# Eight-core attention and expert kernel: expert weights rounded one step earlier, engine orders laid anew, five x16 buffers

## The chip, the cores and the metric

The kernel runs on the 8 cores of one Trainium2 chip, each with TensorE (PE), VectorE (DVE), ScalarE (ACT), GpSimd (POOL) and the queue of SyncE (SP). The metric is the device time of the slowest core in microseconds. No core talks to another.

## What is computed

Two layers, each a gated cross attention and a gated mixture of experts, over `x` and a context of 128 batches x 64 tokens x 128 features (8192 tokens, 16 heads of 8). The first attention is what the change touches:

```python
q = (queries @ Wq + bq).reshape(N, L, H, D)      # queries: layernorm of x
k = (keys @ Wk + bk).reshape(N, S, H, D)         # keys, values: the context
v = (values @ Wv + bv).reshape(N, S, H, D)
sm = jnp.einsum('nlhd,nshd->nlhs', q, k) / math.sqrt(D)
sm = jax.nn.softmax(sm, axis=1)                  # over the queries l, within a batch
attn = jnp.einsum('nlhs,nshd->nlhd', sm, v).reshape(N, L, H * D)
x = x + jnp.tanh(g_xattn[0]) * (attn @ Wo + bo)
```

The first mixture picks the 2 x 8192 best of all (expert, token) scores, so every core needs the scores of all tokens; the rest (eight experts, a second attention by correlation, 32 small experts in the second layer) each core computes for its own 1024 tokens.

## The kernel before, in words

`attention` runs over all 8192 tokens on every core, in 16 groups of 512 tokens (index i or j), each of four tiles of 128 tokens (index t; n = 4i + t counts the tiles). Every engine has its queue written out by one and the same loop, `steps(body)`: for i from -4 to 17 and t from 0 to 3 it calls `body(i, t, n)`, whose `if` lines say which piece of which group or tile this engine issues in this step. "(i, t)" below means this step. An engine runs its queue strictly in the order written; semaphores hold it where it needs another engine's result.

Pieces per group j: `x_high` (ACT, line 354, rounds x to float16), `x_low` (POOL, 450, the rest), `c_high` and `c_low` the same for the context (359, 455); `centre` (PE, 229), `square` (ACT, 364), `variance` (PE, 234), `logarithm` and `root` (ACT, 368, 372); `q_proj` and `k_proj` (PE, 214 to 216), `q_scale` (DVE, 509), `q_high`, `k_high` (ACT, 377, 382), `q_low`, `k_low` (DVE, 513, 518), `v_proj` (PE, 255), `v_evac` (ACT, 391). Then SyncE's `stack(j)`: it waits for `k_low(j)` and `q_low(j)`, writes both to DRAM (`qk_scratch`, line 180, two DMAs), waits until they have landed, and reads them back in a layout with stacked heads: twelve DMAs into QM (189) and three into KS (192).

Pieces per tile n: `score` (PE, 270), `peaks` (DVE, 523, maximum over the queries), `shift` (PE, 280, subtracts it), `exps` (ACT, 399), `halves` (POOL, 462, adds the two halves), `sums` (DVE, 529), `inverse` (DVE, 535), `scale_v` (POOL, 471), `pv` (PE, 296), `o_high` (ACT, 409), `o_low` (DVE, 541), `x1` (PE, 308 to 315), `see` (DVE, 545), `logits` (ACT, 403). The scores have two banks, so score n waits for the exponential of tile n - 2.

Beside this, the attention block prepares the weights of later stages. SyncE loads chunk i of the second layer's expert weights (`raw(i)`, nine chunks, line 204) in its body i, for i from 0 to 8, behind `stack(i + 1)` and the loads of x and context for group i + 3; ACT rounds a chunk (`WFH`, line 427) and POOL takes the rest (`WFL`, line 483). In groups 10 to 12 it loads three experts of the first layer (`WR`, line 207), of which ACT and POOL split two (`WH`, line 431, `WL`, line 488). XRING is the number of x16 buffers; `x_high(j)` waits until `x1` has read the one that it writes over.

SyncE's body, which the change leaves as it is:

```python
if has(i + 1):
    stack(i + 1)
if 2 <= i + 3 < G:
    load_x(i + 3)
    load_ctx(i + 3)
...
if 0 <= i < len(chunks):
    need(sp, wf_lo, i - 1)
    nc.sync.dma_start(raw(i), ins["experts1"][:, chunks[i]]).then_inc(raw_loaded[i % 2], 16)
```

Of the kernel before, what the change touches and what calls it, by code (L numbers as in the profile page):

```python
# [28 lines left out]
WC0 = F0 + FC * D  # L29
RC0 = WC0 + FC + 1  # L30
KTOP = 2 * T
ERING, ZRING, VRING, XRING = 4, 2, 3, 4
HB = H // 2
XC = D + E0
OC = 128
# [50 lines left out]
def has(j):  # L86

    return 0 <= j < G
# [8 lines left out]
def attention(nc, sem, P, W, xg, cg, X, SC, STATS, WR, WH, WL, WFH, WFL, ins, scratch):  # L97


    with ExitStack() as ctx:  # L100
# [40 lines left out]
        FIRST = len(chunks) + 1  # L141
# [12 lines left out]
        def tile(n):  # L154
            return 0 <= n < TILES
# [54 lines left out]
        def _(pe):  # L210
# [114 lines left out]
            def body(i, t, n):  # L325
                if t == 2 and has(i + 2):
                    q_proj(i + 2)
                if tile(n + 1):
                    score(n + 1)
                if t == 1 and has(i + 2):  # L330
                    variance(i + 2)
                if t == 3 and has(i + 2):
                    v_proj(i + 2)
                if tile(n - 4):
                    x1(n - 4)
                if tile(n - 3):
                    pv(n - 3)
                if t == 0 and has(i + 2):
                    centre(i + 2)
                if t == 2 and has(i + 2):  # L340
                    k_proj(i + 2)
                if tile(n + 1):
                    shift(n + 1)
                if t == 0 and OWN <= i - 2 < G:
                    own_x1(i - 2)

            steps(body)

        @block.scalar
        def _(act):  # L350
            def x_high(j):
                act.wait_ge(x_loaded[j % 2], 16 * (j // 2 + 1))
                need(act, x1_done, TPG * (j - XRING + 1))
                nc.scalar.activation(x16[:, j % XRING, 0], xg[:, j % 2, :], ACT.Copy).then_inc(x_hi, 1)  # L354

            def c_high(j):
                act.wait_ge(c_loaded[j % 2], 16 * (j // 2 + 1))
                need(act, v_done, j - 1)
                nc.scalar.activation(c16[:, j % 2, 0], cg[:, j % 2, :], ACT.Copy).then_inc(c_hi, 1)

            def square(j):
                act.wait_ge(centred, j + 1)
                need(act, q_lo, j)
                nc.scalar.activation(sq[:], BQ, ACT.Square).then_inc(squared, 1)

            def logarithm(j):
                act.wait_ge(var, j + 1)
                nc.scalar.activation(sq[:], BQ, ACT.Ln, bias=W["eps"][:, 0:1]).then_inc(log, 1)

            def root(j):  # L370
                act.wait_ge(log, j + 1)
                nc.scalar.activation(sq[:], sq[:], ACT.Exp, scale=-0.5).then_inc(rstd, 1)

            def q_high(j):
                act.wait_ge(q_scaled, j + 1)
                need(act, qk_stored, 32 * j)
                nc.scalar.activation(qk16[:, 0, 0], sq[:], ACT.Identity, bias=W["bq"][:, 0:1]).then_inc(q_hi, 1)

            def k_high(j):
                act.wait_ge(k_done, j + 1)  # L380
                need(act, qk_stored, 32 * j)
                nc.scalar.activation(qk16[:, 1, 0], BK, ACT.Identity, bias=W["bk"][:, 0:1]).then_inc(k_hi, 1)

            def v_evac(j):
                act.wait_ge(v_done, j + 1)
                need(act, v_scaled, TPG * (j - VRING + 1))
                if j == 0:
                    act.wait_ge(zeroed, 2)
                for hh in range(2):
                    rows = slice(64 * hh, 64 * hh + 64)  # L390
                    nc.scalar.activation(v32[rows, j % VRING, :, :, hh, :],
                                         BK[rows].rearrange("p (b h d) -> p b h d", b=NBG, d=DH), ACT.Copy,
                                         scale=1.0 / WSCALE).then_inc(v_out, 1)

            def exps(n):
                s = S[n % 2].rearrange("p u (h l) -> p (u h) l", l=L)
                act.wait_ge(shifted, n + 1)
                need(act, pv_done, n - ERING + 1)
                nc.scalar.activation(ES[:, n % ERING], s, ACT.Exp, scale=DH ** -0.5 / WSCALE ** 2).then_inc(exped, 1)  # L399

            def logits(n):
                act.wait_ge(x1_seen, n + 1)
                nc.scalar.activation(SC[:, :, n], BX[n % 2][:, 128:XC], ACT.Copy).then_inc(x1_logits, 1)

            def o_high(n):
                j, t = n // TPG, n % TPG
                act.wait_ge(pv_done, n + 1)
                need(act, x1_done, n - TPG)
                nc.scalar.activation(OH[:, j % 2, 128 * t:128 * t + 128], BO[n % 2], ACT.Copy).then_inc(o_hi, 1)

            def body(i, t, n):
                if t == 0 and has(i + 2):
                    x_high(i + 2)
                if t == 3 and has(i + 2):
                    q_high(i + 2)
                if t == 1 and has(i + 2):
                    c_high(i + 2)
                if t == 3 and has(i + 2):
                    k_high(i + 2)
                if tile(n - 4):  # L420
                    o_high(n - 4)
                if t == 1 and has(i + 2):
                    square(i + 2)
                k = i - 1
                if t == 3 and 0 <= k < len(chunks):
                    act.wait_ge(raw_loaded[k % 2], 16 * (k // 2 + 1))
                    nc.scalar.activation(WFH[:, chunks[k]], raw(k), ACT.Copy).then_inc(wf_hi, 1)  # L427
                q = i - FIRST - 2
                if t == 3 and 0 <= q < 2:
                    act.wait_ge(w_loaded[q], 16)  # L430
                    nc.scalar.activation(WH[:, q], WR[:, q, 0:WC0], ACT.Copy).then_inc(w_hi, 1)
                if t == 2 and has(i + 1):
                    v_evac(i + 1)
                if tile(n - 5):
                    logits(n - 5)
                if tile(n):
                    exps(n)
                if t == 1 and has(i + 2):
                    logarithm(i + 2)
                if t == 1 and has(i + 2):  # L440
                    root(i + 2)

            nc.scalar.preload_act_table_set(TABLES)
            steps(body)

        @block.gpsimd
        def _(pool):
# [27 lines left out]
                                            [128, HB, 2, 2 * DH]), ALU.mult).then_inc(v_scaled, 1)  # L475

            def body(i, t, n):
                if t == 2 and has(i + 2):
                    c_low(i + 2)
                k = i - 1  # L480
                if t == 2 and 0 <= k < len(chunks):
                    pool.wait_ge(wf_hi, k + 1)
                    nc.gpsimd.tensor_tensor(WFL[:, chunks[k]], raw(k), WFH[:, chunks[k]].bitcast(F32),  # L483
                                            ALU.subtract).then_inc(wf_lo, 1)
                q = i - FIRST - 2
                if t == 2 and 0 <= q < 2:
                    pool.wait_ge(w_hi, q + 1)
                    nc.gpsimd.tensor_tensor(WL[:, q], WR[:, q, 0:WC0], WH[:, q],
                                            ALU.subtract).then_inc(w_lo, 1)
                if tile(n):  # L490
                    halves(n)
                if t == 3 and has(i + 3):
                    x_low(i + 3)
                if tile(n - 1):
                    scale_v(n - 1)

            steps(body)

# [1 line left out]
        def _(dve):  # L500
# [52 lines left out]
            def body(i, t, n):  # L553
                if t == 3 and has(i + 2):
                    q_low(i + 2)
                if t == 3 and has(i + 2):
                    k_low(i + 2)
                if tile(n - 5):
                    see(n - 5)
                if tile(n - 2):  # L560
                    inverse(n - 2)
                if tile(n - 4):
                    o_low(n - 4)
                if t == 2 and has(i + 2):
                    q_scale(i + 2)
                if tile(n + 1):
                    peaks(n + 1)
                if tile(n - 1):
                    sums(n - 1)
                if t == 1 and i == 1:  # L570
                    dve.wait_ge(own_loaded, 16)
                    nc.vector.tensor_scalar(X[:], X[:], W["bo"][:, 0:1], None, ALU.add).then_inc(own_biased, 1)
                    dve.wait_ge(own_biased, 1)
                if t == 0 and OWN <= i - 2 < G:
                    own_result(i - 2)
# [1283 lines left out]
```

## Time and profile before

| | us |
|---|---|
| runs: median (lowest to highest of 3) | 577.41 (576.17 to 577.85) |
| the profiled execution, slowest core | 575.37 |
| its span, first to last instruction (core 5) | 573.8 |
| spans of the other cores | 558.7 to 571.2 |
| attention with what prepares it, from the start of the span | about 286 to 293 |

All rows are of core 5, the slowest. A line such as L427 is the source line, "SPq" the queue of DMA issues, and a bracket behind a row tells how long the engine stood idle before it and what ended that. Of engine busy times the page gives PE 440.2 us, DVE 412.6, ACT 348.3, POOL 325.6.

### The profile page before, as it was taken

The numbers are of one execution on the slowest core, as the hardware profiler recorded it, in microseconds if no ns is written. First come the engines' busy times: TensorE is split into PE (matmuls) and PEld (weight loads), VectorE is DVE, ScalarE is ACT, GpSimd is POOL, SyncE is SP. The second block draws the span as 40 slices with busy tenths as digits, with TensorE's granted clock in tenths as the row PEclk, the third lists the DMA queues.
The fourth block names the chain that finished last, engine by engine and source line by source line (L and its number), as shares of the span: only waits on it lengthen the run. The fifth ranks groups of instructions, "written<-read, shape, count | busy, mean of one in ns | idle before, by whom it ended". The sixth has DMA issues, their size and how long they took to land. (4 is left out here: it accounts for less than half of the span.)

```text
span 573.8 us, 13587 instructions; the slowest of 8 cores (558.7 to 573.8 us)
## 1 busy us (share of the span) xinstructions
PE 440.2 (77%) x5193; PEld 253.6 (44%) x5193; DVE 412.6 (72%) x824; ACT 348.3 (61%) x631; POOL 325.6 (57%) x317
## 2 busy tenths in 40 slices
PE   1547888888888899697777889899656288589986
PEld 1223545555555555454433334434223146367763
DVE  5726767777777688577738989984996408658876
ACT  3236767777777677574338978989842236244453
POOL 2105567777777677566514756765772005359862
PEclk9978989999999899798868989999986678799999
DMA  4145435445554455532000111115221010089600
GB/s 106 35 131 181 121 110 160 135 145 160 159 155 134 135 163 156 165 96 58 2 23 0 38 37 38 39 37 171 88 73 39 1 20 1 9 187 230 171 18 19
DMA packets 40736, 53.72 MB, mean 94 GB/s; under 512 B 6320, under 2 KB 28704, under 8 KB 40672
## 3 DMA queue, kind: packets, MB, share of 16 engines
q1 hardware_dynamic: 40672, 52.86, 32.2%
q8 instruction: 41, 0.67, 0.5%
q14 instruction: 23, 0.19, 0.1%
HBM read 43.76 MB, written 9.08 MB: 92 GB/s over the span
## 5 line engine op out<-in xcount | busy, mean ns | idle before, releaser
L523 DVE TENSOR_REDUCE mx<-P 128x16 bf16<-128x1024 f32 x64 | 78.0, 1220 | 37.8 <-PE P L270 37.7
L462 POOL TENSOR_TENSOR zh<-ES 128x512 f32<-128x512 f32 x64 | 81.6, 1275 | 14.8 <-ACT ES L399 14.5
L858 POOL TENSOR_TENSOR HL<-HS,HH 128x1024 f16<-128x1024 f32 (+1 forms) x30 | 56.4, 1882 | 29.4 <-ACT HH L820 29.4
L399 ACT ACTIVATE ES<-P 128x1024 f32<-128x1024 f32 x64 | 65.5, 1023 | 4.6 <-PE P L280 4.5
L270 PE MATMUL P<-QM,KS 96*64 96x256 f16 x512 | 43.1, 294 | 26.0 <-DMA KS<-qk_scratch 25.9
L1483 POOL TENSOR_TENSOR f_ac<-f_au,CB 128x512 f32<-128x512 f32 x32 | 46.7, 1483 | 23.4 <-DMA CB<-c_dram 16.2
L471 POOL TENSOR_TENSOR VV<-v,rz 128x256 f32<-128x256 f32 x64 | 39.8, 622 | 22.9 <-DVE rz L535 18.7
L820 ACT ACTIVATE HH<-P,WR 128x512 f16<-128x512 f32 x72 | 52.2, 725 | 0.0
L819 ACT ACTIVATE HS<-P,WR 128x512 f32<-128x512 f32 x72 | 51.7, 719 | 0.5 <-PE P L725 0.5
L529 DVE TENSOR_REDUCE zz<-zh 128x16 f32<-128x512 f32 x64 | 43.3, 677 | 12.0 <-POOL zh L462 12.0
L270 PEld LDWEIGHTS P<-QM,KS 96*64 96x64 f16 x512 | 24.3, 114 | 56.0 <-DMA KS<-qk_scratch 33.3
L296 PE MATMUL P<-ES,VV 128*32 128x64 f32 x2048 | 44.0, 228 | 0.5 <-issue 0.5
L1584 DVE TENSOR_TENSOR f_hl<-f_ac,f_hh 128x512 fp32r<-128x512 f32 x32 | 36.6, 1159 | 10.3 <-ACT f_hh L1432 10.3
L280 PE MATMUL P<-mx,w_minus 128*128 128x512 bf16 x128 | 39.9, 394 | 2.3 <-DVE mx L523 2.3
L450 POOL TENSOR_TENSOR x<-xg,x 128x512 f16<-128x512 f32 x16 | 18.6, 1159 | 38.4 <-ACT x L354 38.4
L1424 ACT ACTIVATE f_silu<-P 128x512 f32<-128x512 f32 x34 | 20.4, 599 | 30.0 <-PE P L1359 28.6
L741 PE MATMUL P<-HH,WH 128*128 128x512 f16 x72 | 28.5, 395 | 11.8 <-DVE HL L950 11.8
L296 PEld LDWEIGHTS P<-ES,VV 128*32 128x32 f32 x2048 | 33.2, 114 | 8.0 <-issue 1.3
L725 PE MATMUL P<-XH,WH 128*128 128x512 f16 x72 | 28.6, 397 | 5.1 <-POOL XL L869 4.3
L483 POOL TENSOR_TENSOR WFL<-WR,WFH 128x768 fp32r<-128x768 f32 (+1 forms) x9 | 15.6, 1734 | 28.0 <-ACT WFH L427 28.0
L924 DVE TENSOR_SCALAR_CACHE_REDUCE cmp_<-SC,trial 128x512 f32<-128x512 f32 x45 | 31.2, 743 | 0.0
L1359 PE MATMUL P<-e_XH,WFH 128*128 128x512 f32 x68 | 29.0, 426 | 2.3 <-ACT f_silu L1424 2.3
(326 smaller groups left out, 1325.6 us busy)
## 6 DMA issues: line engine op xcount, KB each, us to landing
qk_scratch<-qk SPq DMA_DIRECT2D x32, 256.0 KB, 3.8
CB<-c_dram SPq DMA_DIRECT2D x32, 256.0 KB, 7.8
QM<-qk_scratch SPq DMA_DIRECT2D x192, 32.0 KB
KS<-qk_scratch SPq DMA_DIRECT2D x48, 128.0 KB
WR<-in_experts SPq DMA_DIRECT2D x9, 514.5 KB, 3.7
xg<-in_xT SPq DMA_DIRECT2D x16, 256.0 KB, 3.4
cg<-in_ctxT SPq DMA_DIRECT2D x16, 256.0 KB, 4.2
WR<-in_experts SPq DMA_DIRECT2D x8, 384.0 KB, 5.0
```

Source lines behind the costliest of these rows:

```text
L270: last = nc.tensor.matmul(S[n % 2][64 * hh:64 * hh + 64, u, 256 * half:256 * half + 256], KS[:, p, g, c0:c0 + 64], QM[:, p, g, :, c0:c0 + 64],
L280: last = nc.tensor.matmul(S[n % 2][:, u, :].rearrange("p (h l) -> p h l", l=L), W["minus"][:], mx[:, n % 2, HB * u:HB * u + HB].unsqueeze( ...
L296: last = nc.tensor.matmul(BO[b][32 * jq:32 * jq + 32, L * u:L * u + L], VV[:, b, u, jq, hg:hg + 2].rearrange("p g e d -> p (g e d)"), ES[: ...
L399: nc.scalar.activation(ES[:, n % ERING], s, ACT.Exp, scale=DH ** -0.5 / WSCALE ** 2).then_inc(exped, 1)
L462: nc.gpsimd.tensor_tensor(zh[:, n % ZRING], e[:, :, 0:L // 2], e[:, :, L // 2:L], ALU.add).then_inc(halved, 1)
L471: nc.gpsimd.tensor_tensor(VV[:, b, :, :, 0:3:2].rearrange("p u q g e d -> p (u q) g (e d)"), v32[:, j % VRING, 2 * t:2 * t + 2].rearrange( ...
L523: nc.vector.tensor_reduce(mx[:, n % 2], S[n % 2].rearrange("p u (h l) -> p (u h) l", l=L), AX.X, ALU.max).then_inc(maxed, 1)
L529: nc.vector.tensor_reduce(zz[:, b], zh[:, n % ZRING], AX.X, ALU.add).then_inc(summed, 1)
L819: nc.scalar.activation(HS[:, u, c, :], P[:, c, :], ACT.Gelu_apprx_tanh, bias=bias).then_inc(gelu_done, 1)
L820: nc.scalar.activation(HH[:, u, c, :], P[:, c, :], ACT.Gelu_apprx_tanh, bias=bias).then_inc(act_hi, 1)
L858: nc.gpsimd.tensor_tensor(HL[:, n % 2, hs], HS[:, n % 2, hs], HH[:, n % 2, hs], ALU.subtract).then_inc(low_back, 1)
L1483: nc.gpsimd.tensor_tensor(ac[:, n % RC, :], au[:, n % RA, :], CB[:, m % RB, k % CQ, :], ALU.mult).then_inc(weighted, 1)
```

## The change

Five edits in `attention`; the instructions stay the same in number and kind.

- XRING from 4 to 5.
- ACT rounds chunk k = i in (i, 3) in place of chunk i - 1, and the first layer's expert q = i - FIRST - 1 in place of i - FIRST - 2 (FIRST is 10). POOL's subtraction of both stays at (i, 2), now behind `halves`.
- ACT's order in a step: `v_evac` from t = 2 to t = 1 and to the front, `square` ahead of `o_high`, `c_high` from t = 1 to t = 0.
- PE: `k_proj` ahead of `pv`, `x1` behind `pv` and `centre`. DVE: `inverse` ahead of `see`, `sums(n - 1)` ahead of `o_low` and `peaks(n + 1)`.
- POOL: `x_low(i + 2)` at t = 0 in place of `x_low(i + 3)` at t = 3, `scale_v(n - 2)` at the front of a step in place of `scale_v(n - 1)` at its end, `c_low` from t = 2 to t = 1 and to the end.

```diff
@@ -29,7 +29,7 @@
 WC0 = F0 + FC * D
 RC0 = WC0 + FC + 1
 KTOP = 2 * T
-ERING, ZRING, VRING, XRING = 4, 2, 3, 4
+ERING, ZRING, VRING, XRING = 4, 2, 3, 5
 HB = H // 2
 XC = D + E0
 OC = 128
@@ -327,18 +327,18 @@
                     q_proj(i + 2)
                 if tile(n + 1):
                     score(n + 1)
+                if t == 2 and has(i + 2):
+                    k_proj(i + 2)
                 if t == 1 and has(i + 2):
                     variance(i + 2)
                 if t == 3 and has(i + 2):
                     v_proj(i + 2)
-                if tile(n - 4):
-                    x1(n - 4)
                 if tile(n - 3):
                     pv(n - 3)
                 if t == 0 and has(i + 2):
                     centre(i + 2)
-                if t == 2 and has(i + 2):
-                    k_proj(i + 2)
+                if tile(n - 4):
+                    x1(n - 4)
                 if tile(n + 1):
                     shift(n + 1)
                 if t == 0 and OWN <= i - 2 < G:
@@ -409,28 +409,28 @@
                 nc.scalar.activation(OH[:, j % 2, 128 * t:128 * t + 128], BO[n % 2], ACT.Copy).then_inc(o_hi, 1)
 
             def body(i, t, n):
+                if t == 3 and has(i + 2):
+                    q_high(i + 2)
+                if t == 1 and has(i + 1):
+                    v_evac(i + 1)
                 if t == 0 and has(i + 2):
                     x_high(i + 2)
-                if t == 3 and has(i + 2):
-                    q_high(i + 2)
                 if t == 1 and has(i + 2):
-                    c_high(i + 2)
+                    square(i + 2)
                 if t == 3 and has(i + 2):
                     k_high(i + 2)
                 if tile(n - 4):
                     o_high(n - 4)
-                if t == 1 and has(i + 2):
-                    square(i + 2)
-                k = i - 1
+                k = i
                 if t == 3 and 0 <= k < len(chunks):
                     act.wait_ge(raw_loaded[k % 2], 16 * (k // 2 + 1))
                     nc.scalar.activation(WFH[:, chunks[k]], raw(k), ACT.Copy).then_inc(wf_hi, 1)
-                q = i - FIRST - 2
+                q = i - FIRST - 1
                 if t == 3 and 0 <= q < 2:
                     act.wait_ge(w_loaded[q], 16)
                     nc.scalar.activation(WH[:, q], WR[:, q, 0:WC0], ACT.Copy).then_inc(w_hi, 1)
-                if t == 2 and has(i + 1):
-                    v_evac(i + 1)
+                if t == 0 and has(i + 2):
+                    c_high(i + 2)
                 if tile(n - 5):
                     logits(n - 5)
                 if tile(n):
@@ -475,8 +475,12 @@
                                             [128, HB, 2, 2 * DH]), ALU.mult).then_inc(v_scaled, 1)
 
             def body(i, t, n):
-                if t == 2 and has(i + 2):
-                    c_low(i + 2)
+                if t == 0 and has(i + 2):
+                    x_low(i + 2)
+                if tile(n - 2):
+                    scale_v(n - 2)
+                if tile(n):
+                    halves(n)
                 k = i - 1
                 if t == 2 and 0 <= k < len(chunks):
                     pool.wait_ge(wf_hi, k + 1)
@@ -487,12 +491,8 @@
                     pool.wait_ge(w_hi, q + 1)
                     nc.gpsimd.tensor_tensor(WL[:, q], WR[:, q, 0:WC0], WH[:, q],
                                             ALU.subtract).then_inc(w_lo, 1)
-                if tile(n):
-                    halves(n)
-                if t == 3 and has(i + 3):
-                    x_low(i + 3)
-                if tile(n - 1):
-                    scale_v(n - 1)
+                if t == 1 and has(i + 2):
+                    c_low(i + 2)
 
             steps(body)
 
@@ -555,18 +555,18 @@
                     q_low(i + 2)
                 if t == 3 and has(i + 2):
                     k_low(i + 2)
+                if tile(n - 2):
+                    inverse(n - 2)
                 if tile(n - 5):
                     see(n - 5)
-                if tile(n - 2):
-                    inverse(n - 2)
+                if tile(n - 1):
+                    sums(n - 1)
                 if tile(n - 4):
                     o_low(n - 4)
                 if t == 2 and has(i + 2):
                     q_scale(i + 2)
                 if tile(n + 1):
                     peaks(n + 1)
-                if tile(n - 1):
-                    sums(n - 1)
                 if t == 1 and i == 1:
                     dve.wait_ge(own_loaded, 16)
                     nc.vector.tensor_scalar(X[:], X[:], W["bo"][:, 0:1], None, ALU.add).then_inc(own_biased, 1)
```

## Rows read from the trace of the kernel before

**Rows 1.** The page: the head and its first part, busy us of each engine.

```profile
span 573.8 us, 13587 instructions; the slowest of 8 cores (558.7 to 573.8 us)
PE 440.2 (77%) x5193; PEld 253.6 (44%) x5193; DVE 412.6 (72%) x824; ACT 348.3 (61%) x631; POOL 325.6 (57%) x317
```

**Rows 2.** Busy time by stretch: length, PE, PEld, DVE, ACT, POOL, granted clock, DMA share, GB/s.

```profile
102.00:192.00 90.00, 75.24 (x1612) 45.84 (x1612) 68.24 (x139) 66.75 (x133) 68.36 (x67) 1.00 0.48 144
...
286.00:574.00 288.00, 221.44 (x947) 122.91 (x947) 211.05 (x427) 169.03 (x283) 150.95 (x139) 0.90 0.23 62
```

**Rows 3.** Waits from 100 to 192 us: us in total, times, longest.

```profile
POOL WFL L483 <- ACT WFH L427: 22.1, 7, 3.2
DVE zz L529 <- POOL zh L462: 9.0, 6, 1.7
...
ACT x L354 <- PE P L315: 4.7, 6, 1.6
```

**Rows 4.** SyncE's DMA issues in order of time: start, us of issue, line, count.

```profile
117.18 0.89 SPq L180 DMA_DIRECT2D qk_scratch<-qk  x2
...
131.29 0.42 SPq L204 DMA_DIRECT2D WR<-in_experts  x1
132.17 0.89 SPq L180 DMA_DIRECT2D qk_scratch<-qk  x2
...
145.14 0.42 SPq L204 DMA_DIRECT2D WR<-in_experts  x1
147.20 0.89 SPq L180 DMA_DIRECT2D qk_scratch<-qk  x2
...
159.54 0.42 SPq L204 DMA_DIRECT2D WR<-in_experts  x1
...
192.18 0.89 SPq L180 DMA_DIRECT2D qk_scratch<-qk  x2
```

**Rows 5.** TensorE in order of time: scores 4i+1 and 4i+2 of groups 5 and 11.

```profile
120.08 0.63 PE L270 MATMUL P<-QM,KS 96*64 96x256 f16 x8
...
124.37 0.63 PE L270 MATMUL P<-QM,KS 96*64 96x256 f16 x8
...
211.71 0.63 PE L270 MATMUL P<-QM,KS 96*64 96x256 f16 x8
...
214.31 0.63 PE L270 MATMUL P<-QM,KS 96*64 96x256 f16 x8
```

**Rows 6.** ScalarE, GpSimd and VectorE in order of time, groups 5 and 11.

```profile
131.36 0.84 ACT L427 ACTIVATE WFH<-WR 128x768 fp32r<-128x768 f32 x1
...
132.40 1.02 ACT L399 ACTIVATE ES<-P 128x1024 f32<-128x1024 f32 x1
...
213.17 1.26 POOL L462 TENSOR_TENSOR zh<-ES 128x512 f32<-128x512 f32 x1
...
218.78 1.21 DVE L523 TENSOR_REDUCE mx<-P 128x16 bf16<-128x1024 f32 x1
219.91 0.68 DVE L529 TENSOR_REDUCE zz<-zh 128x16 f32<-128x512 f32 x1
...
221.57 0.74 DVE L518 SCALAR_TENSOR_TENSOR qk<-P,w_bk,qk 128x512 f16<-128x512 f32 x1
```

**Rows 7.** The nine loads of line 204, from issue to landing.

```profile
DMA to landing us min/median/max: 3.8/4.8/7.1
```

**Rows 8.** End of the block: SyncE and TensorE in order of time; GpSimd's wait there.

```profile
220.52 0.42 SPq L207 DMA_DIRECT2D WR<-in_experts  x1
...
229.33 5.57 SPq L189 DMA_DIRECT2D QM<-qk_scratch  x12
...
254.84 0.89 SPq L180 DMA_DIRECT2D qk_scratch<-qk  x2
...
238.80 1.06 PE L270 MATMUL P<-QM,KS 96*64 96x256 f16 x8 [4.35 <-DMA KS<-qk_scratch]
...
POOL WL L488 <- ACT WH L431: 6.8, 2, 3.4
```

## The prediction, made before the changed kernel was run

> **What bounds the kernel now.** I read the page first: no engine is full over the span of 573.8 us, TensorE is busiest with 77% [rows 1]. Only the attention block is touched by the change, so I read the busy time by stage: from 102 to 192 us, where six groups of four tiles run, TensorE is busy 75.2 of 90 us, VectorE 68.2, ScalarE 66.8, GpSimd 68.4, all at granted clock 1.00 [rows 2]. So the order of the queues and the waits bound it, not an engine. Third, the waits of that stretch: GpSimd's `WFL` waited 22.1 us in 7 groups for ScalarE's `WFH`, 3.2 us each; VectorE's `sums` waited 9.0 us for GpSimd's `halves` [rows 3]. Fourth, SyncE's queue in order of time. The stores of `qk_scratch` start at 117.18, 132.17, 147.20 and so on to 192.18, five intervals of 15.0 us [rows 4]. That is the period of a group. Between two stores SyncE is nearly full: store, wait for its landing, twelve QM issues, three KS issues, the x and context loads, and last the load of the raw expert weights (`raw(i)`), which is issued at 131.29 in the group whose next store starts at 132.17 [rows 4].
>
> Step names: (i, t) is step t of group i. Store(j) is the first DMA of `stack(j)`; it waits for `k_low(j)` at (j-2, 3). `raw(i)` is issued in SyncE's body i, behind `stack(i+1)`.
>
> **The change, part by part.**
>
> *What goes.* ScalarE now rounds chunk i in (i, 3), not chunk i-1. GpSimd's `WFL` of chunk i-1 stands in (i, 2), so it no longer waits for a later step of ScalarE. What that stall costs the group is the step from score 4i+1 to score 4i+2: 4.3 us with it (120.08 to 124.37), 2.6 us without it (211.71 to 214.31, a group without a chunk) [rows 5]. Gain 1.7 us per group by the steps alone. `WL` moves the same way; its stall was 3.4 us, twice (first-layer weights, in groups 12 and 13) [rows 8].
>
> *What comes.* ScalarE's in-order queue now waits for `raw(i)` in (i, 3). Before, ScalarE stood there at 131.36 (group 5, rounding chunk 4) [rows 6], and raw(5) was issued only at 131.29 [rows 4]. Its landing takes 3.8 to 7.1 us, median 4.8 [rows 7], so it is in SBUF at about 136.1 and ScalarE would stand still for 4.7 us. Behind it in ScalarE's queue are `logits` and `exps(4i+3)`, which ran at 132.40 [rows 6]. Behind those wait GpSimd's `halves(4i+3)`, VectorE's `sums` and TensorE's score 4i+5, since a score bank is free only after the exponential two tiles back.
>
> *What the new wait makes of the period.* It closes a loop over two groups: issue of raw(i), landing, `WFH(i)`, `exps(4i+3)`, four steps, `k_low(i+3)`, store(i+3), SyncE's chain, issue of raw(i+2). The terms:
> - Issue to landing: 4.8 (3.8 to 5.4; the 7.1 I give to the first chunk) [rows 7].
> - `WFH` to score 4i+5: from the start of the rounding to that of the exponential 1.04, the exponential 1.02 [rows 6], and 0.1 of hand-over: 2.15.
> - Score 4i+5 to score 4i+6: `sums` now stands ahead of `peaks`, so the peak waits for the half sums: 1.26 (`halves`) + 0.68 (`sums`) + 1.21 (`peaks`) [rows 6], and an estimated 1.0 for `o_low`, `shift` and the hand-overs (2.6 us of the same step without that wait, less a peak of 1.21, leave 1.4 for score, shift and hand-overs [rows 5, 6]): 4.15.
> - Score 4i+6 to the end of `k_low`: 214.31 to 222.31, 8.0 us [rows 5, 6]. `q_low` and `k_low` now run ahead of one `sums`, which gives back 0.68; the peak of step 2 starts some 0.2 later for the same reason: 7.5.
> - `k_low` to store: 0.05. Store to the next raw issue: 14.1, 13.0 and 12.3 us in three groups [rows 4]. The first has a QM issue of 6.7 us, the last has the longest pause between load and store. The new pause is longer still; I take 12.6.
>
> Sum 4.8 + 2.15 + 4.15 + 7.5 + 0.05 + 12.6 = 31.25 us for two groups, 15.6 for one, against 15.0: +0.6 us. ScalarE gets round to its next rounding 13.0 us after the last, so it waits 2.6 us in each group. From raw(0) to raw(8) the loop turns eight times: +5 us at store(11).
>
> *What the rest does.* `k_proj` ahead of `pv`, `v_evac` at t = 1, `c_high` at t = 0 and `c_low` at t = 1 bring `k_high` and the low context half forward. `k_low` is then set by `q_low` and VectorE's own queue, so they are worth nothing beyond the 0.68 above; the cover is VectorE's peak of step 2, 1.21 us [rows 6], and without it they could bring no more than that. The fifth x16 buffer takes away ScalarE's wait for `x1` (4.7 us in 6 groups, 0.8 each [rows 3]); behind it is `exps(4i)`, whose shift is issued after that same `x1`, so I take 0 to -0.3 us. `c_high` at t = 0 asks for a load issued ahead of `raw`, landed when `raw` has landed: nothing. `x1` behind `pv` and `centre` lets the shift start no earlier, as both stand ahead of it in either order: 0, at worst 0.5 us in a step where `x_low` is late.
>
> *The end of the block.* Three loads of first-layer weights are issued in groups 10 to 12, as before. There SyncE's chain rules: load at 220.52, the store behind it lands so late that QM starts at 229.33, score 52 waits until 238.80 [rows 8]. A store that comes later than before just behind such a load passes the delay on. In group 13 `WL`'s stall goes, between 238.80 and the store at 254.84 [rows 8]: of 3.4 us there I count, as in the other groups, what the step loses, 1.7, less 0.2 for the store's place behind a late load: -1.5. So +5.2 from the loop, -1.5 here, +0.3 for the rest: +4.0 us. The feed-forward and the second layer (from 286 us on [rows 2]) have the same instructions: 0.
>
> The profiled execution took 575.4 us (span 573.8) and becomes 579.4. The median of the runs, 577.4, lies 2.0 us above it, so I forecast 577.4 + 4.0 = 581.4.
>
> The Trainium skill, SBUF — State Buffer, section "The DMA setup-cost knee", models a DMA as about 2 us and its bytes at 436 GB/s; an estimate by that page gives 384 KB in 2.9 us. With 2.9 in place of 4.8 the loop would be 29.35 us, 14.7 per group, and the sum would be 577.4 - 2.6 - 1.5 = 573.3. Of the nine chunk loads here none landed in under 3.8 us, so the trace disagrees for this load, with eight cores loading at once.
>
> **The rivals.**
> 1. *The loop closes in less than 30.0 us, and the kernel is faster.* Mechanism: the same raw load, but landing and path from rounding to `k_low` together stay below 30.0 - 12.65 = 17.35 us, where I have 18.6. For it: the path was put together from steps that may overlap better (the 4.15 us step has halves and sums in series, and 2.6 us is what the same step takes without a wait). With 2.6 there and a landing of 4.2: 29.1, 14.55 per group, -3.6, with the end -1.5: 572.5 (571 to 575.7). Against it: `sums` is in front of `peaks` in VectorE's order now, and the peak cannot pass it; and the landing alone, at its shortest of 3.8 [rows 7], still leaves 30.25. Chance 0.19. A landing as the Trainium skill's page SBUF — State Buffer has it would end in this rival too.
> 2. *ScalarE hardly waits.* Then the loop over the landing of KS binds, which runs from a store over its score to the store two groups on and takes 30.0 us now [rows 4]: less the stall of 1.7 and the 0.68 of `k_low` 27.6, 13.8 per group, -1.2 each in nine groups and -1.5 at the end: 565 (to 570.5). Against it: the raw load is issued in the very microsecond at which ScalarE gets there [rows 4, 6]. It decides if ScalarE arrives 4.8 us later in its group than now. Chance 0.10.
> 3. *The two roughly cancel*, 575.7 to 579.1: the loop at 15.0 to 15.3. Chance 0.16.
> 4. *The wait costs more*: landing 5.4, path 14.3, SyncE's chain 13.3, as in the groups with a QM issue of 6.7 us: 33.0, 16.5 per group, +12: 589 (587 on). Chance 0.10.
> 5. The change may not do what it says: if `raw` were a load issued a group earlier, the wait would be nil; SyncE's body shows that it isn't. It is rival 2.
>
> **How the numbers follow.** Forecast 581.4 (579.1 to 587), chance 0.45; the rest as given. About 0.3% is what a measurement of this kernel can tell from no change. Faster by more than that: 0.19 + 0.10 = 0.29. Within it: 0.16. Slower: 0.45 + 0.10 = 0.55. The range takes in rivals 1 and 3 and stops short of most of 2 and 4: 570.5 to 587.
>
> **What would show each step.** `WFL`'s waits for `WFH` should be gone; in their place ScalarE's `WFH` should wait for the raw load in nine groups, 2.6 us in the middle ones and 4 to 5 in the first. Stores of `qk_scratch` should lie 15.6 us apart on the average from group 2 to 9. The pause between a raw issue and the next store should be near 3 us where it is 0.5 to 2.6 now. KS landings should hold up TensorE less in these groups. I am wrong if `WFH` doesn't wait, if the stores stand closer than 15.0 us, or if a group's step from score 4i+5 to 4i+6 stays at 2.6 us.

## The result, and the profile after

| | before | after |
|---|---|---|
| runs, ratio with its 95% interval | 1 | 1.0115, interval 1.0063 to 1.0167 |
| profiled execution, slowest core | 575.37 us | 580.81 us |
| its span (core 5 in both) | 573.8 us | 579.2 us |
| last score of the attention block on core 5, start | 277.2 us | 286.6 us |

The changed kernel is 1.15% slower, some 6.6 us (3.6 to 9.6 by the interval); 4.0 were forecast. (The plain median of its four runs, 588.6 us, holds two runs in which one die ran at a lower clock; the ratio leaves those out.) The page's head and first part, after, against [rows 1]:

```profile
span 579.2 us, 13585 instructions; the slowest of 8 cores (554.8 to 579.2 us)
PE 441.8 (76%) x5193; PEld 251.5 (43%) x5193; DVE 425.4 (73%) x824; ACT 347.5 (60%) x631; POOL 326.6 (56%) x317
```

The busy time of one engine grew much with the same number of instructions: VectorE's, 425.4 against 412.6 us (no other's by more than 1.6). That is no wait; some of its instructions became longer. The busy time from 102 to 192 us, columns as in [rows 2]:

```profile
102.00:192.00 90.00, 73.78 (x1533) 44.94 (x1525) 73.67 (x128) 60.95 (x124) 63.76 (x62) 0.94 0.47 144
```

Fewer instructions of every engine fit in the same 90 us (VectorE 128 against 139), so the rate of tiles fell here. The waits of changed kernel and kernel before from 53 to 192 us; first after, then before:

```profile
ACT WFH L427 <- DMA WR<-in_experts: 34.2, 9, 6.9
PEld P L270 <- DMA KS<-qk_scratch: 10.0, 4, 3.4
```

```profile
POOL WFL L483 <- ACT WFH L427: 28.0, 9, 3.3
PEld P L270 <- DMA KS<-qk_scratch: 14.5, 9, 2.9
```

GpSimd's stall of 28.0 us is gone, and ScalarE's rounding waits 34.2 us for the raw load, in all nine groups. Scores wait less for KS, probably since they are reached later. ScalarE's queue, the first six of those roundings:

```profile
57.89 0.84 ACT L427 ACTIVATE WFH<-WR 128x768 fp32r<-128x768 f32 x1 [6.72 <-DMA WR<-in_experts]
72.46 0.84 ACT L427 ACTIVATE WFH<-WR 128x768 fp32r<-128x768 f32 x1 [0.57 <-DMA WR<-in_experts]
93.23 0.84 ACT L427 ACTIVATE WFH<-WR 128x768 fp32r<-128x768 f32 x1 [6.89 <-DMA WR<-in_experts]
110.23 0.84 ACT L427 ACTIVATE WFH<-WR 128x768 fp32r<-128x768 f32 x1 [4.34 <-DMA WR<-in_experts]
124.84 0.84 ACT L427 ACTIVATE WFH<-WR 128x768 fp32r<-128x768 f32 x1 [1.93 <-DMA WR<-in_experts]
141.18 0.84 ACT L427 ACTIVATE WFH<-WR 128x768 fp32r<-128x768 f32 x1 [4.26 <-DMA WR<-in_experts]
```

The waits are uneven, 0.47 to 6.89 us over all nine. The loop spans two groups, so two turns of it are interleaved, and the two need not have the same length. One turn of the loop, group 5, in SyncE's queue:

```profile
136.85 0.42 SPq L204 DMA_DIRECT2D WR<-in_experts  x1
139.62 0.89 SPq L180 DMA_DIRECT2D qk_scratch<-qk  x2
144.01 5.45 SPq L189 DMA_DIRECT2D QM<-qk_scratch  x12
...
152.17 0.42 SPq L204 DMA_DIRECT2D WR<-in_experts  x1
156.36 0.90 SPq L180 DMA_DIRECT2D qk_scratch<-qk  x2
160.74 6.72 SPq L189 DMA_DIRECT2D QM<-qk_scratch  x12
...
169.85 0.42 SPq L204 DMA_DIRECT2D WR<-in_experts  x1
```

raw(5) is issued at 136.85, `WFH` starts at 141.18, `k_low(8)` ends at 156.27 and store(8) starts at 156.36, raw(7) is issued at 169.85: 33.0 us for two groups, 16.5 for one. The mean of the seven intervals from store(3) to store(10) is 16.5 us as well; before it was 15.4. The two stores of the changed kernel, then those of the kernel before:

```profile
74.49 0.89 SPq L180 DMA_DIRECT2D qk_scratch<-qk  x2
...
189.86 0.89 SPq L180 DMA_DIRECT2D qk_scratch<-qk  x2
```

```profile
69.14 0.89 SPq L180 DMA_DIRECT2D qk_scratch<-qk  x2
...
177.19 0.89 SPq L180 DMA_DIRECT2D qk_scratch<-qk  x2
```

What I had not counted stands in VectorE's and GpSimd's queues, each in order of time:

```profile
153.30 2.31 DVE L513 SCALAR_TENSOR_TENSOR qk<-sq,w_bq,qk 128x512 f16<-128x512 f32 x1
155.53 0.74 DVE L518 SCALAR_TENSOR_TENSOR qk<-P,w_bk,qk 128x512 f16<-128x512 f32 x1
...
153.25 1.81 POOL L487 TENSOR_TENSOR WFL<-WR,WFH 128x768 fp32r<-128x768 f32 x1
```

`q_low` (L513), which took 0.74 us in the groups with a chunk before, now takes 2.31: it starts 0.05 us behind GpSimd's `WFL` and ends 0.55 behind its end. `k_low`, next on VectorE, starts after `WFL` has ended and has its old length. Before, `WFL` stood waiting for ScalarE at this moment, and so ran after `q_low`:

```profile
145.59 0.74 DVE L513 SCALAR_TENSOR_TENSOR qk<-sq,w_bq,qk 128x512 f16<-128x512 f32 x1
...
147.31 1.82 POOL L483 TENSOR_TENSOR WFL<-WR,WFH 128x768 fp32r<-128x768 f32 x1 [3.21 <-ACT WFH L427]
```

The stall that the change took away had kept the two apart. The sixteen `q_low` of core 5 grew from 13.2 to 25.8 us, which is 12.6 of VectorE's additional 12.8.

### The profile page after: what moved, and what is told of

Same layout as the page of the kernel before. It is cut to its first block and busy times, and to the rows that moved or that the text cites. A ratio compares the mean times of both kernels' runs of the same rounds, so it can differ in the third digit from the quotient of the medians.

```text
span 579.2 us, 13585 instructions; the slowest of 8 cores (554.8 to 579.2 us)
## 1 busy us (share of the span) xinstructions
PE 441.8 (76%) x5193; PEld 251.5 (43%) x5193; DVE 425.4 (73%) x824; ACT 347.5 (60%) x631; POOL 326.6 (56%) x317
## 5 line engine op out<-in xcount | busy, mean ns | idle before, releaser
L270 PE MATMUL P<-QM,KS 96*64 96x256 f16 x512 | 43.4, 295 | 25.6 <-DMA KS<-qk_scratch 23.6
L1483 POOL TENSOR_TENSOR f_ac<-f_au,CB 128x512 f32<-128x512 f32 x32 | 46.3, 1473 | 23.9 <-DMA CB<-c_dram 15.1
L296 PE MATMUL P<-ES,VV 128*32 128x64 f32 x2048 | 46.2, 234 | 13.3 <-ACT SC L403 11.0
L296 PEld LDWEIGHTS P<-ES,VV 128*32 128x32 f32 x2048 | 35.2, 117 | 36.3 <-issue 33.3
L280 PE MATMUL P<-mx,w_minus 128*128 128x512 bf16 x128 | 42.0, 413 | 3.4 <-DVE mx L523 3.4
L545 DVE BATCH_NORM_STATS2 STATS<-P 128x6 f32<-128x128 f32 x64 | 17.8, 278 | 36.0 <-PE P L315 34.7
L1584 DVE TENSOR_TENSOR f_hl<-f_ac,f_hh 128x512 fp32r<-128x512 f32 x32 | 35.3, 1118 | 10.0 <-ACT f_hh L1432 10.0
L741 PE MATMUL P<-HH,WH 128*128 128x512 f16 x72 | 29.7, 412 | 10.8 <-DVE HL L950 10.8
L255 PE MATMUL P<-w_v_rows,w_one_rows 128*64 128x64 f16 x256 | 20.7, 209 | 13.6 <-DVE qk L518 13.6
```

The costliest lines, as they stand in the source:

```text
L270: last = nc.tensor.matmul(S[n % 2][64 * hh:64 * hh + 64, u, 256 * half:256 * half + 256], KS[:, p, g, c0:c0 + 64], QM[:, p, g, :, c0:c0 + 64],
L280: last = nc.tensor.matmul(S[n % 2][:, u, :].rearrange("p (h l) -> p h l", l=L), W["minus"][:], mx[:, n % 2, HB * u:HB * u + HB].unsqueeze( ...
L296: last = nc.tensor.matmul(BO[b][32 * jq:32 * jq + 32, L * u:L * u + L], VV[:, b, u, jq, hg:hg + 2].rearrange("p g e d -> p (g e d)"), ES[: ...
L1483: nc.gpsimd.tensor_tensor(ac[:, n % RC, :], au[:, n % RA, :], CB[:, m % RB, k % CQ, :], ALU.mult).then_inc(weighted, 1)
L1584: nc.vector.tensor_tensor(hl[:, n % RH, :], product(n), hh[:, n % RH, :].bitcast(F32), ALU.subtract).then_inc(lo, 1)
```

## The experiments

Eleven runs of ten kernels (e11 is e1 again), each timed beside the kernel before. Stores are those of `qk_scratch` on the slowest core of the profiled execution, the mean interval from store(3) to store(10) ("from the third to the tenth" in the expectations). That core is not the same one everywhere: it is core 5 in the kernel before, the changed kernel, e1, e5 and e6, core 1 in e3, e4, e7, e9 and e11, core 3 in e8 and e10, core 7 in e2. Within one profile the interval differs by up to 1.0 us among the odd cores, so small differences of this column say little by themselves. Every kernel computes the whole function.

| label | ratio to before, interval | stores apart, us | `WFH` waits, us | `WFL` waits, us |
|---|---|---|---|---|
| (kernel before) | 1 | 15.4 | 0 | 28.0 |
| (changed kernel) | 1.0115 (1.0063 to 1.0167) | 16.5 | 34.2 | 0 |
| e1_round_late | 0.9876 (0.9807 to 0.9946) | 14.6 | 0 | 9.9 |
| e11, the same again | 0.9912 (0.9877 to 0.9947) | 15.0 | 0 | 10.0 |
| e2_load_early | 1.0002 (0.9965 to 1.0039) | 15.3 | 0 | 0 |
| e3_wfl_at_1 | 1.0073 (1.0039 to 1.0106) | 15.7 | 33.9 | 0 |
| e4, both | 0.9878 (0.9819 to 0.9936) | 14.8 | 0 | 0 |
| e5_before_round_early | 1.0110 (1.0045 to 1.0176) | 15.6 | 28.4 | 0 |
| e6_before_wfl_behind_halves | 0.9952 (0.9919 to 0.9985) | 15.0 | 0 | 9.9 |
| e7_round_late_vector_order_before | 0.9904 (0.9876 to 0.9932) | 15.1 | 0 | 10.5 |
| e8_round_late_four_x16 | 0.9948 (0.9917 to 0.9979) | 15.1 | 0 | 8.6 |
| e9_round_late_wfl_at_3 | 0.9917 (0.9882 to 0.9952) | 14.7 | 0 | 0 |
| e10, e4 with VectorE's order before | 0.9982 (0.9955 to 1.0009) | 15.3 | 0 | 0 |

### Is it the early rounding, or the new orders?

**e1_round_late**: the changed kernel with the rounding back where it was.

```diff
-                k = i
+                k = i - 1
...
-                q = i - FIRST - 1
+                q = i - FIRST - 2
```

> The changed kernel with one part undone: ScalarE rounds chunk i - 1 and expert i - FIRST - 2 again. Theory (the wait for the raw load costs the time, and GpSimd's WFL beside q_low adds to it): ScalarE's rounding waits 0 us for the load, WFL waits for ScalarE again and so begins behind q_low, which is back at 0.75 us; stores of qk_scratch 15.0 us apart or less; 572 to 578 us. Rival (the new orders, sums ahead of peaks above all, cost the time): it stays above 581 us and the stores stay over 15.5 us apart.

Measured 571.06 us, ratio 0.9876: not only back at the kernel before but under it, and 0.9 us below the theory's range. GpSimd's wait, from the grouped rows of this kernel, and VectorE's `q_low`:

```profile
L487 POOL TENSOR_TENSOR WFL<-WR,WFH 128x768 fp32r<-128x768 f32 (+1 forms) x9 | 15.6, 1728 | 9.9 <-ACT WFH L427 9.9
L513 DVE SCALAR_TENSOR_TENSOR qk<-sq,w_bq,qk 128x512 f16<-128x512 f32 x16 | 12.4, 772 | 1.6 <-ACT qk L377 1.6
```

The new orders (with the fifth buffer) are a gain, and the early rounding costs more than they bring. With `WFL` behind `halves`, 9.9 us of waiting are left of 28.0, and `halves` no longer stands behind them; e6 below has that order by itself.

**e5_before_round_early**: the other way round, the kernel before with the early rounding alone.

```diff
-                k = i - 1
+                k = i
...
-                q = i - FIRST - 2
+                q = i - FIRST - 1
```

> The kernel before with one part of the change alone: ScalarE rounds chunk i and expert i - FIRST - 1. Theory (the wait for the raw load costs more than GpSimd's stall gives): rounding waits 25 to 35 us in all for the load, WFL waits 0 us for ScalarE, stores 15.5 to 16.5 us apart from the third to the tenth, 579 to 586 us. Rival (in the order before, the rounding ahead is a gain and only the new orders spoil it): 570 to 575 us.

Measured 582.64 us, ratio 1.0110, `WFH` waiting 28.4 us. The rounding alone costs as much as the whole change. Together with e1 this settles which part is to blame, in either order of the queues. The long `q_low` is hardly there in e5: the sixteen take 16.1 us on core 5, against 25.8 in the changed kernel.

### The two mechanisms apart: the load's wait and q_low beside WFL

**e2_load_early** issues each raw load one body of SyncE earlier (into the buffer that is free by then):

```diff
-                if 0 <= i < len(chunks):
-                    need(sp, wf_lo, i - 1)
-                    nc.sync.dma_start(raw(i), ins["experts1"][:, chunks[i]]).then_inc(raw_loaded[i % 2], 16)
+                if 0 <= i + 1 < len(chunks):
+                    need(sp, wf_lo, i)
+                    nc.sync.dma_start(raw(i + 1), ins["experts1"][:, chunks[i + 1]]).then_inc(raw_loaded[(i + 1) % 2], 16)
```

> The changed kernel with the raw load of chunk i + 1 in SyncE's body i, one group earlier. Theory: ScalarE's rounding waits for the load in none of the middle groups, q_low still takes over 2 us beside WFL, stores some 15.0 us apart in place of 16.5; 572 to 578 us. Rival (the load's wait is only where a wait for the landing of KS shows otherwise): KS waits take its place, over 2.5 us in each group, and the time stays above 580 us.

Measured 577.19 us, ratio 1.0002. ScalarE waits for no load, which takes 1.1% off the changed kernel. The rival's sign came in part: TensorE's scores waited 32.5 us for KS on the slowest core, against 23.6 in the changed kernel, but the time did not stay above 580 us. (The profiled execution of e2 was its fastest, 572.27 us, 4.9 below its median.) `q_low` came out otherwise than expected. Its row and that of `WFL`, ns min/median/max:

```profile
L513 DVE SCALAR_TENSOR_TENSOR qk<-sq,w_bq,qk x16: 743/752/2327, 24.9 to 252.0; 128x512 f16<-128x512 f32 x16
L487 POOL TENSOR_TENSOR WFL<-WR,WFH x9: 1461/2253/2348, 71.1 to 194.6; 128x768 fp32r<-128x768 f32 x8, 128x384 fp32r<-128x384 f32 x1
```

In most groups VectorE was first here, and GpSimd's `WFL` is the long one: its median is 2253 ns, against 1800 to 1824 in every other kernel. One such group, VectorE's two rows first:

```profile
102.06 0.75 DVE L513 SCALAR_TENSOR_TENSOR qk<-sq,w_bq,qk 128x512 f16<-128x512 f32 x1
102.74 0.74 DVE L518 SCALAR_TENSOR_TENSOR qk<-P,w_bk,qk 128x512 f16<-128x512 f32 x1
...
102.21 2.31 POOL L487 TENSOR_TENSOR WFL<-WR,WFH 128x768 fp32r<-128x768 f32 x1
```

`k_low` (L518), which reads one operand from PSUM, lies wholly beside `WFL` here and keeps its 0.74 us.

**e3_wfl_at_1** leaves the load and moves GpSimd's `WFL` and `WL` from t = 2 to t = 1, behind `c_low`, which goes ahead of them in the body:

```diff
+                if t == 1 and has(i + 2):
+                    c_low(i + 2)
...
-                if t == 2 and 0 <= k < len(chunks):
+                if t == 1 and 0 <= k < len(chunks):
...
-                if t == 2 and 0 <= q < 2:
+                if t == 1 and 0 <= q < 2:
...
-                if t == 1 and has(i + 2):
-                    c_low(i + 2)
```

> The changed kernel with GpSimd's WFL and WL at t = 1, behind c_low, in place of t = 2, so that they don't run beside q_low. Theory (q_low beside WFL puts 1.7 us into each loop of two groups): q_low back at 0.75 us, the loads' waits stay and grow, stores 15.7 us apart in place of 16.5, 576 to 581 us. Rival (q_low's length is hidden): time as the changed kernel, 581 to 586 us.

Measured 581.38 us, ratio 1.0073, which is 0.4 us above the theory's range and within the rival's; stores 15.7 us apart as expected, and the waits for the load did not grow but stayed at 33.9. The sixteen `q_low` take 14.6 us in place of 25.8. Against the changed kernel the intervals of the ratios overlap (1.0039 to 1.0106, 1.0063 to 1.0167), so by time alone this step is open. The stores lie closer on each of the four odd cores (15.2 to 15.8 us against 15.9 to 16.5), and e4 against e2 decides it.

**e4_load_early_wfl_at_1** has both edits.

> Both: raw load a group earlier and WFL and WL at t = 1. Theory: neither the wait for the load nor a long q_low; then the loop over the landing of KS binds, 14.2 us per group, 566 to 572 us, below the kernel before. Rival (SyncE's queue is full by itself, and the new orders cost as much as they bring): stores 15.0 us apart, 575 to 579 us.

Measured 570.94 us, ratio 0.9878. Against e2, which differs only in the place of `WFL`, that is 1.2% (0.9819 to 0.9936 against 0.9965 to 1.0039). Against e3, which differs only in the place of the load, it is 1.9%. So each mechanism is there with the other taken away, and each seems to hide a part of the other: in the changed kernel the place of `WFL` is worth 0.4%, within the noise, and the load's wait 1.1%. e4 and e1 rest on three runs each; e11, the kernel of e1 in five runs, came out 0.4% higher than e1, and the 1.2% may be off by as much. A rival for it is that `WFL` at another step changes what stands behind it in GpSimd's queue; e9 below moves it too, where it doesn't meet `q_low` either way, and gains nothing that the runs can tell. The stores are 14.8 us apart, not the 14.2 of the theory. In a row of the grouped view, what holds TensorE's scores in e4:

```profile
L270 PE MATMUL P<-QM,KS 96*64 96x256 f16 x512 | 42.6, 291 | 33.9 <-DMA KS<-qk_scratch 33.9
```

33.9 us of waiting for KS, against 25.9 in the kernel before (core 1 and core 5; on core 5 of e4 it is 35.1): with both stalls gone, the scores wait for KS. That the loop over KS sets the period then is likely, but no run takes this wait away.

### What the new orders bring

**e6_before_wfl_behind_halves**: the kernel before, with `halves(n)` issued ahead of `WFL` and `WL` in GpSimd's body, and nothing else.

```diff
+                if tile(n):
+                    halves(n)
                 k = i - 1
...
-                if tile(n):
-                    halves(n)
```

> The kernel before with one part of the new orders alone: GpSimd's WFL and WL behind halves(n) in the same step, everything else as it was. Theory (what the new orders bring without the early rounding is that halves no longer stands behind the stalled WFL): WFL's wait for ScalarE falls from 28 us to some 10, stores 14.6 to 14.9 us apart, 570 to 574 us. Rival (the gain is in the other orders, k_low ahead of one sums above all): 575 to 578 us.

Measured 574.11 us, ratio 0.9952. `WFL` waits 9.9 us, as in e1. It is a gain of 0.5%, about half of the 0.9 and 1.2% of e11 and e1, at a time between those of theory and rival: one line brings about half, other orders or the buffer the rest. One reason may be `q_low`, which meets `halves` (`zh`) in this order of the queues:

```profile
L513 DVE SCALAR_TENSOR_TENSOR qk<-sq,w_bq,qk x16: 752/1151/1243, 24.5 to 249.8; 128x512 f16<-128x512 f32 x16
```

Its median is 1151 ns, against 743 in the kernel before and 760 in e1. What that costs was not measured apart.

**e7_round_late_vector_order_before**: e1 with VectorE's order as it was.

```diff
-                if tile(n - 2):
-                    inverse(n - 2)
                 if tile(n - 5):
                     see(n - 5)
-                if tile(n - 1):
-                    sums(n - 1)
+                if tile(n - 2):
+                    inverse(n - 2)
...
                 if tile(n + 1):
                     peaks(n + 1)
+                if tile(n - 1):
+                    sums(n - 1)
```

> e1_round_late with VectorE's order as in the kernel before (see, inverse, o_low, peaks, sums). Theory (sums ahead of peaks costs where halves is late and gives 0.68 us to k_low, about even): 570 to 574 us. Rival (the new VectorE order is a gain of its own): 575 us or more; rival (it is a cost): under 569 us.

Measured 570.34 us, ratio 0.9904. VectorE's order makes no difference that these runs can tell, with the rounding late.

**e8_round_late_four_x16**: e1 with four x16 buffers. **e11_round_late_again**: e1 in five rounds, for this comparison.

```diff
-ERING, ZRING, VRING, XRING = 4, 2, 3, 5
+ERING, ZRING, VRING, XRING = 4, 2, 3, 4
```

> e1_round_late with four x16 buffers in place of five. Theory (the wait for x1 stands ahead of nothing that is due sooner): ScalarE's x_high waits for x1 again, 15 to 20 us in all, and the time stays within 1.5 us of e1_round_late, 570 to 573 us. Rival (the fifth buffer is a gain): 574 us or more.

> e1_round_late once more, in five rounds, for the fifth buffer's worth against e8_round_late_four_x16 (ratio 0.9948). Theory (the buffer is worth nothing): 0.991 to 0.996 of the kernel before. Rival (it is worth 2 us or more): 0.991 or less.

Measured 573.50 us (0.9948) and 571.44 us (0.9912). The intervals overlap from 0.9917 to 0.9947. e8 lies between its theory and its rival, and e11 at the border of the two of its own. ScalarE's `x_high` on the slowest core, in e8, waited

```profile
  PE P L315: 37.8, 12
```

37.8 us for `x1`, twice what I had expected, and not at all with five buffers (e1, e11). Whether that wait is hidden stays open: the fifth buffer is worth between nothing and some 4 us.

### Can it be better still?

**e9_round_late_wfl_at_3**: e1 with `WFL` and `WL` at t = 3, behind `halves`, where ScalarE's rounding has just been done.

> e1_round_late with GpSimd's WFL and WL at t = 3 behind halves and c_low, where ScalarE's rounding of the same step stands ahead of them. Theory (the rest of the stall, 9.9 us in all, is partly hidden): WFL waits for ScalarE under 2 us in all, q_low 0.75 us, stores some 14.5 us apart, 568 to 572 us, within 2 us of e1_round_late. Rival (the 9.9 us count in full): under 566 us.

Measured 569.75 us, ratio 0.9917. All three, e1's two measurements and e9, agree within their intervals: the 9.9 us of waiting that e9 takes away cost nothing that these runs can tell.

**e10_load_early_wfl_at_1_vector_before**: e4 with VectorE's order as in e7.

> e4_load_early_wfl_at_1 with VectorE's order as in the kernel before. Theory (the VectorE order makes no difference): 569 to 573 us. Rival (with the stalls gone, sums ahead of peaks is the next late wait): under 567 us.

Measured 574.42 us, ratio 0.9982, above the theory's range, while the rival lay below it: here the new order of VectorE is worth 1.0% (e4: 0.9819 to 0.9936, e10: 0.9955 to 1.0009), where in e7 it was worth nothing that could be told. The caution on e4's three runs holds here too. One row of each kernel, `peaks` with the idle time ahead of it, e4 first:

```profile
L523 DVE TENSOR_REDUCE mx<-P 128x16 bf16<-128x1024 f32 x64 | 78.0, 1218 | 23.8 <-PE P L270 23.7
```

```profile
L523 DVE TENSOR_REDUCE mx<-P 128x16 bf16<-128x1024 f32 x64 | 78.1, 1220 | 36.4 <-PE P L270 36.3
```

On the other odd cores it is the same (21.3 to 23.8 us in e4, 32.4 to 37.7 in e10). But that sort of difference also shows between e1 (28.3 us) and e7 (38.5 us), which take the same time, so this row doesn't explain it. It stays open.

Versions that beat the kernel before by 0.8 to 1.2%, and the changed one by 2.0 to 2.4%: e1 and e11 (one kernel), e4, e7 and e9. Their intervals overlap, so none of them is the best by these runs.

## Why the prediction was right, and where it was not

Point by point, by its own steps:

- **What goes.** `WFL`'s waits for ScalarE were gone in the changed kernel, as said. Their price was in part misread: I took 1.7 us per group as bought by the early rounding, but in e6 the order of one line, with the rounding late, takes the wait from 28.0 to 9.9 us and brings 0.5%, and e9, which takes the last 9.9 away from e1, brings nothing that can be told.
- **What comes.** Right: `WFH` waits for the raw load in nine groups of nine, with `exps`, `halves` and the scores behind it. e2 and e5 show it from both sides: take the wait out of the changed kernel, and 1.1% goes; put the early rounding alone in the kernel before, and 1.1% comes, although GpSimd's stall goes with it.
- **The loop.** Right in its stations, too small in its size: 31.25 us forecast, 33.0 measured. Term by term in group 5: landing 4.3 (4.8 forecast); from `WFH` to score 26 at 147.69, 6.5 (6.3); from there to the end of `k_low` 8.6 (7.5); hand-over 0.1; store to raw issue 13.5 (12.6). The mis-sized terms are the third, where `q_low` was taken at the length that it had while GpSimd stood waiting and measured 2.31 us for 0.74, and the last, since the QM issue took 6.72 us in this turn as it had in one of three before. The first of the two is the step that failed: without it the third term would be 7.0. This loop is as long as that of rival 4, which I had given 0.10, and like that rival it made store(11) some 12 us late on core 5 (see the sum).
- **The new wait of 2.6 us per group.** The mean of nine is 3.8 us, and not even: 6.9, 4.3, 1.9, 4.3 in a row. I had taken the two interleaved turns as equal, and a rounding every 13.0 us without the wait, for which I had shown no row; 16.5 less 3.8 is 12.7.
- **Orders and buffer taken at 0 to +0.3.** Wrong by sign and size. With the rounding late they bring 0.9 to 1.2%. I had argued that each moved piece was covered by another, and had not asked what they bring without the early rounding. In the changed kernel their gain doesn't show: e5, which has none of them, takes the same time with the shorter `q_low` (16.1 us in all for 25.8). That the new orders' gain and the cost of the long `q_low` cancel there fits the runs, but no run shows it. `WFL` behind `halves`, worth 0.5% by itself, stands in the list of the change, and I had not priced it apart from the early rounding.
- **The sum.** Store(11) came 11.8 us later than before (203.99 against 192.18), not 5.2 (the working above it gives 5.0), and store(15) 9.7 us (264.58 against 254.84), not some 4. On the cores 1, 3 and 7 store(11) came 7.6 to 8.5 us later. The span of core 5 grew by only 5.4, since after the last score it took 292.6 us against 296.6. No instruction differs there. TensorE's granted clock did: 0.92 against 0.89 from the last score on, with 223.7 us of busy time against 228.2. On the cores 1, 3 and 7 the same remainder changed by 0.0, -1.7 and -1.0, so I take it for scatter of single executions; on core 5 the clock goes with it. So the time came near the forecast partly by luck: two errors, the loop too short and that remainder, lie on opposite sides in the profiled execution.
- **The clock** doesn't explain it: from 53 to 192 us core 5 was granted 0.90 in the changed kernel and 0.98 before, but 0.95 in e1 and 0.93 in e4, which are faster than both, and core 7 of e11 had 0.90 with its stores 15.0 us apart. A small share in the 16.5 us of core 5 is not ruled out.
- **The landing of the load.** The nine loads landed in 3.7 to 7.4 us, median 4.7; the term in my sum was 4.8. By the Trainium skill's model (SBUF — State Buffer, "The DMA setup-cost knee") the estimate was 2.9 us, and in my sum that made the change a gain (573.3, without the +0.3 for the rest); the measurement decides against it for this load. Even with that estimate, the other terms of group 5 as measured would have given 31.6 us for two groups, more than the 30.9 before.

## What to carry to other kernels

When a step is moved ahead in an in-order queue, ask where its data is at that moment, not only who waited for the step: a wait taken off one engine came back, dearer, as a wait on a DMA at the engine that holds the scores. And where a stall is removed, look at what will now run side by side; here it had kept two instructions apart of which one holds up the other. Often the order of one line within the same step (what stands behind the wait) gives the gain without moving the wait at all.

## What the runs showed of the hardware

**VectorE and GpSimd hold each other up.** `q_low` reads both operands from SBUF; beside GpSimd's `WFL` of a whole chunk it took 2.31 to 2.43 us in the changed kernel in place of 0.74, and in e2, where it mostly started first, `WFL` took 2253 ns in place of some 1820. Beside `halves` it took 1.15 us (e6). `k_low`, with one operand in PSUM, kept 0.74 wholly beside `WFL` (102.74 us in e2). The Trainium skill, SBUF — State Buffer, section "Who interferes with whom", says that a VectorE instruction with two SBUF inputs contends with a GpSimd instruction that reads SBUF, and that the issue order decides who blocks; the trace agrees on both (in one group, at 136.46 us, the long `q_low` is recorded 0.02 us ahead of `WFL`, in the others behind it).

**The same DMAs take longer to issue on the odd cores.** Twelve QM issues in the kernel before, core 4 and core 5:

```profile
130.76 4.08 SPq L189 DMA_DIRECT2D QM<-qk_scratch  x12
```

```profile
137.31 5.45 SPq L189 DMA_DIRECT2D QM<-qk_scratch  x12
```

The shortest is 4.07 us on every even core and 5.44 on every odd one, in both kernels. The loop through SyncE is shorter by that on core 4, and the change cost it nothing, though ScalarE waited 27.8 us for loads there as well: the changed kernel's stores are 15.1 us apart (71.32 to 177.20), against 15.2 before (66.34 to 172.87), and its span went from 561.8 to 562.0 us. The even cores lost 0.2 us at most or gained by the change (core 2: 558.7 to 554.8), the odd ones lost 5.4 to 8.7 us, and the slowest core, an odd one in every profile here, sets the time. Why the issue differs no run here shows, nor whether the odd cores are the slowest because of it.
